# Expert results weighted on their way out of PSUM and summed by accumulating scatters

**Profiler page.** One profiled execution on the slowest core, in us unless ns is written; L12 is line 12 of the kernel. 1 busy time (PEld: TensorE's weight loads), 2 busy tenths in 40 slices (PEclk: granted clock), 3 DMA queues, 4 the chain that ended last, 5 costly groups with the idle time before them and its releaser, 6 DMA issues. The chain is left out here.

```text
span 1888.4 us, 28973 instructions
## 1 busy us (share of the span) xinstructions
PE 1725.7 (91%) x10116; PEld 956.8 (51%) x10116; DVE 1096.2 (58%) x2072; ACT 595.9 (32%) x816; POOL 491.3 (26%) x511
## 2 busy tenths in 40 slices
PE   7999999999999999999999999999849999999800
PEld 3454444444555544555555444444436666777500
DVE  6766868755676434788743312434457777766365
ACT  4442223223355311333311111100125555555211
POOL 2212111278544376000000000222211111111066
PEclk9999999999999999999999999999969999999955
DMA  6210101201110143102122121322178888888554
GB/s 230 77 61 24 45 23 45 79 24 48 43 45 23 55 168 114 49 23 86 64 91 67 35 67 38 105 91 89 74 288 304 300 303 300 302 304 294 223 177 144
DMA packets 68624, 232.45 MB, mean 123 GB/s; under 512 B 12352, under 2 KB 12608, under 8 KB 68544
## 3 DMA queue, kind: packets, MB, share of 16 engines
q1 hardware_dynamic: 39600, 141.80, 21.4%
q0 software_dynamic: 28944, 89.59, 13.6%
HBM read 187.02 MB, written 44.34 MB: 123 GB/s over the span
## 5 line engine op out<-in xcount | busy, mean ns | idle before, releaser
L751 PE MATMUL ps<-wslot,act_hi 128*128 128x512 f16 x1280 | 486.2, 380 | 2.4 <-DVE act_lo L1487 1.5
L752 PE MATMUL ps<-wslot,act_hi 128*128 128x512 f16 x1280 | 486.1, 380 | 0.0
L753 PE MATMUL ps<-wslot,act_lo 128*128 128x512 f16 x1280 | 485.8, 380 | 0.0
L753 PEld LDWEIGHTS ps<-wslot,act_lo 128*128 128x128 f16 (+1 forms) x1280 | 125.4, 98 | 151.7 <-issue 1.1
L751 PEld LDWEIGHTS ps<-wslot,act_hi 128*128 128x128 f16 (+1 forms) x1280 | 125.4, 98 | 142.4 <-issue 4.1
L752 PEld LDWEIGHTS ps<-wslot,act_hi 128*128 128x128 f16 (+1 forms) x1280 | 125.4, 98 | 139.0 <-issue 0.8
L2034 DVE SCALAR_TENSOR_TENSOR wslot<-stage,wslot 128x1024 f16<-128x1024 f32 x128 | 153.0, 1223 | 52.9 <-ACT wslot L1398 52.1
L525 POOL DMA_INDIRECT bucket_rows<-pay,idx x157 | 167.6, 1068 | 50.5 <-issue 45.1
L1140 PE MATMUL ps<-xT_hi,wslot 128*128 128x256 f16 x544 | 149.1, 274 | 0.0
L1141 PE MATMUL ps<-xT_lo,wslot 128*128 128x256 f16 x544 | 149.0, 274 | 0.0
L1142 PE MATMUL ps<-xT_hi,wslot 128*128 128x256 f16 x544 | 149.0, 274 | 0.0
(11 more groups left out here) (298 smaller groups left out, 2866.7 us busy)
## 6 DMA issues: line engine op xcount, KB each, us to landing
stage<-in_weights SPq DMA_DIRECT2D x208, 512.0 KB, 4.9
moe_rows<-yo POOLq DMA_DIRECT2D x34, 512.0 KB
b_bc<-in_b SPq DMA_DIRECT2D x17, 512.0 KB, 6.3
xin<-in_x SPq DMA_DIRECT2D x10, 512.0 KB, 5.8
xin<-in_x POOLq DMA_DIRECT2D x10, 512.0 KB, 5.1
mixed<-mo POOLq DMA_DIRECT2D x10, 512.0 KB, 3.8
xm<-mixed POOLq DMA_DIRECT2D x10, 512.0 KB, 4.4
y<-yb POOLq DMA_DIRECT2D x10, 512.0 KB, 4.2
```

The source lines that it names most:

```text
L751: pe.matmul(ps[:, b, :], lh, w_at(s, pos, 0, 0, 512), start=(pos == 0), stop=False)
L752: pe.matmul(ps[:, b, :], lh, w_at(s, pos, 1, 0, 512), start=False, stop=False)
L753: m = pe.matmul(ps[:, b, :], ll, w_at(s, pos, 0, 0, 512), start=False, stop=(pos == KC - 1))
```

**Timings so far.**

- time, three runs: 1890.48, 1892.86 (median), 1893.2 us
- the profiled execution's own time: 1889.92 us
- its span in the trace: 1888.4 us
- TensorE busy: 1725.7 us (91%)
- VectorE busy: 1096.2 us (58%)
- ScalarE busy: 595.9 us (32%)
- GpSimd busy: 491.3 us (26%)
- first product of the groups, all engines' view: about 1403 us
- last matmul of the groups starts: 1784.17 us

**Reference program.**

```python
def _L0_ffn_ref(hidden_states, router_w, router_b, w1, b1, w2, b2, ln_w, ln_b):
    flat = hidden_states.reshape(-1, h)
    logits = flat @ router_w.T + router_b
    topk_vals, topk_idx = jax.lax.top_k(logits, TOP_K)       # TOP_K = 2
    topk_w = jax.nn.softmax(topk_vals, axis=-1)
    out = jnp.zeros_like(flat)
    for e in range(n_exp):                                    # 8 experts
        cw = jnp.sum(jnp.where(topk_idx == e, topk_w, 0.0), axis=-1)
        y = jax.nn.gelu(flat @ w1[e].T + b1[e], approximate=False)
        y = y @ w2[e].T + b2[e]
        out = out + y * cw[:, None]
    out = out.reshape(b, s, h) + hidden_states
    return _layernorm(out, ln_w, ln_b)
...
x = x + _L0_ffn_ref(_layernorm(x, axis=-1)[None], ...)[0]
```

**Change tried.** Instead of the DRAM buffer in slot order there is one in node order, `sums`, into which the `y` rows are written first (in the stage before the routing, beside the write of `y` itself). A second set of 40 small matmuls in the routing gives the combination weight of every slot. ScalarE multiplies the bias by that weight (two more activations of 128x1024 in each group, after the first Gelu), and VectorE's PSUM read multiplies by the weight. Each of the 34 tiles then goes to the node rows by an indirect DMA that adds, each issued when the one before has landed; empty slots go to 128 spare rows. The final stage loads the sums by plain DMAs on SyncE's queue and no longer gathers, weights or adds. The indices are read in place, so the copies of them ahead of each gather are gone, and GpSimd's loop over the groups is unrolled.

```diff
+            for h in range(2):
+                sp.wait_ge(S[f"yo_out{h}"], 32 * (MOE_GROUPS // 2 + (1 - h)))
+            for c in range(T):
+                if c == 2:
+                    sp.wait_ge(S["x_in2"], 48)
+                if c > 3:
+                    sp.wait_ge(S[f"x_in{c % 4}"], tail_full(c - 4))
+                sp.dma_start(acc[:, c, :], sum_d[:, c, :]).then_inc(S[f"x_in{c % 4}"], 16)
...
-                pool.dma_start(y_d[:, ds(c, 1), :].rearrange("p a d -> p (a d)"), yb[:, j, :])\
-                    .then_inc(S[f"rows_out{j}"], 16)
+                for rows_d in (y_d, sum_d):
+                    pool.dma_start(rows_d[:, ds(c, 1), :].rearrange("p a d -> p (a d)"), yb[:, j, :])\
+                        .then_inc(S[f"rows_out{j}"], 16)
...
-                for h in range(2):
-                    pool.wait_ge(S["y_evac"], 4 * g + 2 * h + 2)
-                    settle(pool)
-                    pool.dma_start(moe_rows[ds(256 * g + P * h, P), :], yo[:, par, h, :]).then_inc(S[f"yo_out{par}"], 16)
+            def add_rows(n):
+
+                g = n // 2
+                pool.wait_ge(S["y_evac"], 2 * n + 2)
+                if n % 2 == 1:
+                    pool.wait_ge(S[f"yo_out{g % 2}"], 32 * (g // 2) + 16)
+                elif n > 0:
+                    pool.wait_ge(S[f"yo_out{1 - g % 2}"], 32 * ((g + 1) // 2))
+                pool.indirect_dma_start(
+                    out=sum_rows, out_offset=bass.IndirectOffsetOnAxis(ap=sum_i[:, n:n + 1].bitcast(U32), axis=0),
+                    in_=yo[:, g % 2, n % 2, :], in_offset=None, compute_op=ALU.add).then_inc(S[f"yo_out{g % 2}"], 16)
...
-            def take(c, j):
-                for k in range(TOP):
-                    n = TOP * c + k
-                    pool.tensor_copy(gidx[:, 2 * j + k, :], slot_i[:, k, ds(c, 1)]).then_inc(S["idx_copied"], 1)
-                    pool.wait_ge(S["idx_copied"], MOE_TILES + n + 1)
-                    settle(pool)
-                    pool.indirect_dma_start(
-                        out=yg[:, j, k, :], out_offset=None, in_=moe_rows,
-                        in_offset=bass.IndirectOffsetOnAxis(ap=gidx[:, 2 * j + k, :].bitcast(U32), axis=0))\
-                        .then_inc(S[f"xg_in{j}{k}"], 16)
...
+            pe.wait_ge(S["r_1h"], 2)
+            for k in range(TOP):
+                for t in range(T):
+                    for part in range(2):
+                        m = pe.matmul(ps[:, 7, 0:MOE_TILES], row_1h[:, k, t, :], tile_cw[:, k, t, part, :],
+                                      start=(k == 0 and t == 0 and part == 0),
+                                      stop=(k == TOP - 1 and t == T - 1 and part == 1))
+            m.then_inc(S["nodes_ready"], 1)
+            pe.wait_ge(S["nodes_made"], 2)
...
                     act.activation(gelu_hi[:, f, :], g32[:, f % 2, :], ACT.Copy, scale=SX).then_inc(S["g_hi"], 1)
                     if not last:
+                        if f == 0:
+                            weigh_bias(g, par)
                         for j in range(2):
...
+            def weigh_bias(g, par):
+
+                act.wait_ge(S[f"b2_in{par}"], 16 * trips(g) + 16)
+                if not (isinstance(g, int) and g == 0):
+                    act.wait_ge(S["y_evac"], 4 * g)
+                settle(act)
+                for h in range(2):
+                    m = act.activation(b2_cw[:, h, :], b2_bc[:, par, :], ACT.Copy, scale=cw_slot[:, ds(2 * g + h, 1)])
+                m.then_inc(S["b2_weighed"], 1)
...
-                    dve.scalar_tensor_tensor(yo[:, par, h, hh * 512:(hh + 1) * 512], ps[:, 4 + b, :], 1.0 / (SW * SX),
-                                             b2_bc[:, par, hh * 512:(hh + 1) * 512], ALU.mult, ALU.add)\
+                    dve.scalar_tensor_tensor(yo[:, par, h, hh * 512:(hh + 1) * 512], ps[:, 4 + b, :],
+                                             cw_y[:, ds(2 * g + h, 1)], b2_cw[:, h, hh * 512:(hh + 1) * 512],
+                                             ALU.mult, ALU.add)\
                         .then_inc(S["y_evac"], 1)
...
-                for k in range(TOP):
-                    if k == 1:
-                        dve.wait_ge(S["e_sum"], 2 * c + 1)
-                    dve.scalar_tensor_tensor(a, yg[:, j, k, :], cw[:, k, ds(c, 1)], a, ALU.mult, ALU.add)\
-                        .then_inc(S["e_sum"], 1)
-                dve.wait_ge(S["e_sum"], 2 * c + 2)
+                dve.wait_ge(S[f"x_in{c % 4}"], tail_full(c))
```

More of the change, by code:

```diff
@@ L87, in program @@
         y_d = y_rows.rearrange("(t p) d -> p t d", p=P)
-        moe_rows = dram("moe_rows", [MOE_TILES * P, D])
+        sum_rows = dram("sums", [NP + P, D])
+        sum_d = sum_rows[0:NP, :].rearrange("(t p) d -> p t d", p=P)
         top = [-(-nc.sbuf_base // 64) * 64]
@@ L260, in program @@
         iota_m = w("iota_m", [P, P])
+        spare = w("spare", [P, 4])
+        slot_node = w("slot_node", [P, MOE_TILES])
+        slot_empty = w("slot_empty", [P, MOE_TILES])
         row_1h = w("row_1h", [P, TOP, T, P], F16)
         tile_1h = w("tile_1h", [P, TOP, T, MOE_TILES], F16)
+        tile_node = w("tile_node", [P, TOP, T, MOE_TILES], F16)
+        tile_cw = w("tile_cw", [P, TOP, T, 2, MOE_TILES], F16)
+        cw = w("cw", [P, TOP, T])
+        cw_part = w("cw_part", [P, 2, TOP, T], F16)
+        slot_i = w("slot_i", [P, TOP, T], I32)
         assert w.at <= r_adj + 4 * 6 * D
@@ L274, in program @@
         b2_bc = w("b2_bc", [P, 2, D])
-        cw = w("cw", [P, TOP, T])
-        slot_i = w("slot_i", [P, TOP, T], I32)
         expert_i = w("expert_i", [P, MOE_GROUPS], I32)
         node_i = w("node_i", [P, MOE_TILES], I32)
-        gidx = w("gidx", [P, 4, 1], I32)
+        sum_i = w("sum_i", [P, MOE_TILES], I32)
+        cw_slot = w("cw_slot", [P, MOE_TILES])
+        cw_y = w("cw_y", [P, MOE_TILES])
         nmr = w("nmr", [P, 2])
@@ L285, in program @@
         stage2 = w("stage2", [P, 2, D])
+        b2_cw = w("b2_cw", [P, 2, D])
         x1in = put("x1in", [P, T, D], F32, r_slot + 2 * 4 * 4096)
@@ L289, in program @@
         w = Work(r1, r2)
-        yg = w("yg", [P, 2, TOP, D])
         fin = w("fin", [P, 2, D])
@@ L306, in program @@
             s_ready s_biased s_out0 s_out1 s_in0 s_in1 a_ready a_scaled a_sum h_hi h_lo f_s f_g
-            f_x1a f_x1 f_stat f_var f_rstd f_y f_T f_yhi f_ylo f_lg r_step r_exp acc_in r_const r_tot
+            f_x1a f_x1 f_stat f_var f_rstd f_y f_T f_yhi f_ylo f_lg r_step r_exp r_const r_tot
             r_before experts_made r_1h nodes_ready nodes_made stage_in2 stage_in3 xg_in00 xg_in01 xg_in10
@@ L310, in program @@
             x1_plus e_nmr e_n e_w e_x prep_step passed res_in0 res_in1 res_out0 res_out1 rows_out0
-            rows_out1 e_sum idx_copied bias_in xin_in0 xin_in1 out0 out1 bsum_in""".split()
+            rows_out1 b2_weighed bias_in xin_in0 xin_in1 out0 out1 bsum_in""".split()
         S = {n: ctx.enter_context(nc.semaphore(n)) for n in names}
@@ L332, in stage_full, with tail_full @@
             return 16 * (4 * (batch - 1) + i + 1)
+        def tail_full(c):
+            return (32 if c % 4 == 3 else 48) + 16 * (c // 4 + 1)
         def settle(eng):
@@ L430, in _ @@
             sp.wait_ge(S["w_lo"], 8 * (DENSE + 1))
-            sp.wait_ge(S["nodes_made"], 1)
+            sp.wait_ge(S["nodes_made"], 2)
             for j in range(2):
@@ L659, in _ @@
                 .then_inc(S["r_const"], 1)
+            pool.iota(spare[:, 0:1].bitcast(I32), pattern=[[1, 1]], base=NP + 1, channel_multiplier=1)\
+                .then_inc(S["r_const"], 1)
             f_body(T - 1, 1, True)
+            pool.dma_start(sum_rows[NP:NP + P, :], yb[:, 1, :]).then_inc(S["rows_out1"], 16)
             for j in range(2):
-                pool.wait_ge(S[f"rows_out{j}"], 16 * T // 2)
+                pool.wait_ge(S[f"rows_out{j}"], 32 * (T // 2) + 16 * j)
             for j in range(2):
                 pool.wait_ge(S[f"res_out{j}"], 16 * T)
-            pool.dma_start(acc[:], y_d).then_inc(S["acc_in"], 16)
             pool.wait_ge(S["f_ylo"], T)
@@ L670, in _ @@
             pool.wait_ge(S["nodes_made"], 1)
-            def gather(g, par):
-                for h in range(2):
[L675 to L681, removed]
-                    settle(pool)
-                    pool.indirect_dma_start(
-                        out=xg[:, par, h, :], out_offset=None, in_=y_rows,
-                        in_offset=bass.IndirectOffsetOnAxis(ap=gidx[:, b, :].bitcast(U32), axis=0))\
-                        .then_inc(S[f"xg_in{par}{h}"], 16)
@@ L688, in _ @@
[L688 to L695, removed]
-                    pool.wait_ge(S["y_evac"], 4 * g + 2 * h + 2)
-                    settle(pool)
-                    pool.dma_start(moe_rows[ds(256 * g + P * h, P), :], yo[:, par, h, :]).then_inc(S[f"yo_out{par}"], 16)
-            with pool.Fori(0, MOE_GROUPS // 2 - 1) as i:
-                group_move(2 * i, 0)
-                group_move(2 * i + 1, 1)
@@ L703, in _ @@
```

(105 more changed lines are left out.)

**Forecast.** GpSimd was taken to pace the final stage's ten tiles, and TensorE to have no wait in the groups before the change. Sum: 1892.9 - 17 + 10 + 1.5, less about 1, gives 1886 us, range 1870 to 1910.

**After the run.** Slower: a run takes 1.8% more time than it did.

The changed kernel takes 1925.22 us (median of 4 runs, 1922.55 to 1929.52) against 1891.67 us before: a ratio of 1.0182, with a 95% interval of 1.0157 to 1.0207. It is 1.8% slower, above the forecast range. The profiled execution spans 1921.0 us against 1888.4 us.

The account below looks back on a forecast made before the run.

Parts of the forecast that it names:

- The final stage: Last stage: nine tile periods some 2.4 us shorter, its start some 3 to 4 us later; gain about 17 us.
- The start: Routing, ahead of the groups: 1 to 2 us longer; gathers without index copies save about 1 us.
- ScalarE's stall of TensorE: In 16 groups: two more activations delay the second Gelu, TensorE waits some 0.6 us each for a PSUM bank; 10 us.
- The step that failed: In the groups: later conversions and staging loads slip by 2 us, yet the last transposed tile comes about in time.
- The term that was mis-sized: In the groups: the adding scatter also reads its destination, some 1 MB more per group; nothing to 8 us in all.
- The strongest way to end slower: In every group: busier DMA queues lift staging loads 1 to 2 us, TensorE loses 2 us; about 1907 us.
- The chance given to slower: Whole kernel: 0.30 for ending slower, beside 0.53 for faster by over 0.2% and 0.17 for within 0.2%.

**Why the prediction was wrong.**

It forecast 1886 us and faster; the kernel took 1925.2, slower by 33.6.

The main cause: two additions to the groups, the weighing of the bias on ScalarE and the adding in the scatters, stretch one loop, in which a staging buffer is converted, freed and loaded again, and they overran its slack together. With the bias unweighted and scatters that only write, the kernel took 1860.7 us. With the adding put back alone it took 1879.4 (+18.7), with the weighing put back alone 1879.9 (+19.2), and with both 1925.2 (+64.5), 27 us more than the two single costs added up. The profiled executions show it in the groups by themselves: 379.6 us with neither, 402.7 with the adding, 396.9 with the weighing, 441.9 with both, and 378.6 before the change.

Point by point:

- The final stage. Said: nine tiles at some 2.4 us less, minus a later start, a gain of 17 us. The step was right and a little small. A tile went from 8.33 to 5.3 us, and the first statistics began 1.4 us later after the last results than before (16.4 us against 15.0), not 3 to 4. The stage gained 25.2 us.
- The start. Said: routing 1 to 2 us longer, less 1 for gathers without index copies. The first Gelu came 5.6 us earlier. 2.1 us of this lie ahead of the routing. Before, TensorE waited 9.5 us for the first gathers, and after, no such wait is listed: the gathers are issued about 1.3 us apart instead of 2, and the 5 MB load that was issued ahead of them is gone. Which of the two counts more was not tried. Part of it went back: TensorE now waited 5.3 us for VectorE's work around the second set of routing matmuls (3.5 and 1.8).
- ScalarE's stall of TensorE. Said: the second Gelu comes 2 us later and TensorE waits 0.6 us per group for its PSUM bank, 10 us in all. That wait is there: 5.9 us, 0.4 at the longest.
- The step that failed: that later conversions and staging loads slip by 2 us "but the last transposed tile still comes about in time". It did not. TensorE waited 31.4 us in all for the low part of that tile. The profile before shows how little room there was, in one group (start, duration):

```profile
1579.46 1.22 DVE L2016 SCALAR_TENSOR_TENSOR xT_lo<-ps,xT_hi 128x1024 f16<-128x1024 f32 x1
...
1582.85 1.04 PE L761 MATMUL ps<-ident,xg 128*128 128x128 f32 x8
```

The tile's low part was done at 1580.68 us, and the next group's transposes, which wait for it, began 2.2 us later; over the groups this slack is 2.0 to 2.5 us. The weighing pushed the second Gelu back by 2.1 us (from 2.72 to 4.82 us behind the first) and so took about all of that slack, and nothing was left for a slower load. The slip was taken with staging loads that still land in 5.4 us; they took 7.4 us between 1500 and 1600 us. Slower loads alone do not make the loss: with the bias unweighted they took 7.1 us from 1410 to 1770 us, where the changed kernel's took 6.4, and that kernel was 46 us faster. What came with the weighing is the late start: in one group the first new load was issued 5.4 us after the first Gelu instead of 3.3, the DMA engines stood nearly idle around that time (a busy share of 0.09), and the loads then fell together with the second scatter and the gathers. With the same weighing moved behind the conversions the kernel took 1884.7 us, so the place of the work made 41 us.

- The term that was mis-sized: the adding was put at nothing to 8 us, as 1 MB more to read per group, and at nothing in the sum. Alone it costs 18.7 us, and beside the weighing 45.3 (1925.2 - 1879.9).
- A term that was missing: TensorE's matmuls took longer too, 19 us more of busy time over the groups beside 42.4 us more idle time. An estimate from one-microsecond rows (each row's busy time multiplied by what its granted clock lacked to 1.00) puts 12 of the 19 us down to stretches at the lower clock, which followed five of the gaps; the rest stays open.
- The strongest way to end slower was named rightly (staging loads 1 to 2 us later, the last transposed tile late in each group) and priced at 2 us per group, 1907 us. The groups lost 63.3 us, about 4 us for each of 16. The chance given to slower, 0.30, was too low: the profile before showed the stage's DMA engines busy 81% of the time, its conversions already waiting for loads (42.9 us in all), and the slack of 2.0 to 2.5 us.

**What to carry to other kernels.**

A stage whose bottleneck engine never waits says nothing about how much slack the feeding loop has: follow that loop (free buffer, load, conversion) and count the microseconds left at its last step (2.0 to 2.5 here), before adding work to any engine or queue in it. Additions to one loop are not to be summed each against the full slack: two that cost 19 us each cost 64.5 together. Work that has no hurry belongs behind the work that frees a buffer, on an engine that takes its work in order; that alone was worth 41 us here, and 9 us once the gathers had been moved between the two scatters (1900.1 against 1891.5 us).

**What the runs showed of the hardware that was not expected.**

An indirect DMA that adds 128 rows of 4 KB into DRAM landed in a median of 6.1 to 8.2 us, against 3.4 to 3.6 us for one that writes the same rows. The counted bytes do not show the adding, but the engines' time does: with the bias unweighted, the queue of scatters and gathers took 35.7% of the 16 engines for 29.89 MB when adding, and 22.6% for 30.94 MB when writing. An estimate from these two: at 22.6 / 30.94 = 0.730% per MB the 29.89 MB would have taken 21.8%, so adding took 13.9% of 360 us more, 50 us, which is 1.7 us of all sixteen engines for each of the 29 scatters issued. It puts all of the difference down to the scatters, though the gathers in the same queue landed later too (10.8 us against 7.5).

A gap of 2.60 us in TensorE's work was followed by some 3 us at a granted clock of 0.5 to 0.7, while a gap of 3.19 us elsewhere in the groups was followed by none. Over the groups the loss came to about 1.4 times the idle time: 61.5 us for 42.9 us idle. The clock is only part of it: with scatters that only write, the groups took 18.3 us longer than before for 13.0 us idle, also 1.4 times, at a mean granted clock of 1.00. Why was not followed up.
